# Bias and peak subtraction of a softmax moved to TensorE, with exponentials straight from PSUM

**Trace summary.** One profiled execution on the slowest core, in us unless ns is written; L12 is line 12 of the kernel. 1 busy time (PEld: TensorE's weight loads), 2 busy tenths in 40 slices (PEclk: granted clock), 3 DMA queues, 4 the chain that ended last, 5 costly groups with the idle time before them and its releaser, 6 DMA issues.

```text
span 127.8 us, 4987 instructions
## 1 busy us (share of the span) xinstructions
PE 101.2 (79%) x2140; PEld 77.3 (60%) x2140; DVE 101.1 (79%) x286; ACT 69.8 (55%) x136; POOL 57.7 (45%) x83
## 2 busy tenths in 40 slices
PE   0027962899959989988999999868589679999990
PEld 0014742578745868865777487555366558678990
DVE  3987449699998798995999799999999869756121
ACT  4010420135994839889943980876566727597520
POOL 1820957479734194442346205602200304619990
PEclk9999999559999999999999999999968977999999
DMA  2699993000000000000000000000000000000014
GB/s 55 153 369 300 310 396 136 0 5 5 5 0 5 5 0 5 3 5 5 0 5 0 5 0 0 5 0 5 5 0 5 5 5 0 5 3 0 5 41 123
DMA packets 3760, 6.33 MB, mean 50 GB/s; under 512 B 746, under 2 KB 2826, under 8 KB 3738
## 3 DMA queue, kind: packets, MB, share of 16 engines
q1 hardware_dynamic: 3592, 5.92, 13.7%
q10 hardware_dynamic: 146, 0.09, 0.3%
HBM read 5.48 MB, written 0.52 MB: 47 GB/s over the span
## 4 chain that ended last, share of the span: by engine, by line
DVE 45%; PE 32%; issue 8%; DMA 7%; POOL 3%; ACT 1%; ACTq 0%; DVEq 0%; POOLq 0%
PE ps L717 7%; DMA expert_sb<-in_consts 6%; DVE stats L839 5%; DVE ks L914 5%; PE ps L724 4%; DVE norm L849 4%; PE ps L683 4%; DVE peak L937 3%; PE ps L708 3%; DVE sc L945 3%; POOL rstd L384 3%; DVE pt L957 3%; DVE mv L842 2%; PE ps L655 2%; DVE sc L926 2%
## 5 line engine op out<-in xcount | busy, mean ns | idle before, releaser
L384 POOL TENSOR_TENSOR rstd<-rstd,half_pow 128x2 f32<-128x2 f32 x20 | 14.4, 721 | 53.5 <-DVE rstd L844 53.2
L717 PE MATMUL ps<-feat,w_sb 128*128 128x256 f32 x64 | 18.7, 402 | 0.3 <-ACT feat L508 0.3
L724 PE MATMUL ps<-w_sb,ks 128*128 128x128 f32 x128 | 17.3, 279 | 0.1
L724 PEld LDWEIGHTS ps<-w_sb,ks 128*128 128x128 f32 x128 | 16.3, 192 | 1.6 <-ACT ks L554 0.5
L554 ACT ACTIVATE ks<-ps,cols_sb 128x256 f32<-128x256 f32 x32 | 13.3, 476 | 5.7 <-PE ps L717 5.6
L533 ACT COPY vs<-ps 32x256 f32<-32x256 f32 x32 | 11.6, 362 | 1.7 <-PE ps L655 1.1
L717 PEld LDWEIGHTS ps<-feat,w_sb 128*128 128x128 f32 x64 | 11.0, 199 | 1.6 <-ACT feat L508 0.6
L683 PE MATMUL ps<-ks,qT 32*32 32x128 f32 x512 | 10.3, 288 | 0.5 <-issue 0.5
L914 DVE SCALAR_TENSOR_TENSOR ks<-ps,cols_sb,const_sb 128x1024 f32<-128x1024 f32 x8 | 10.2, 1274 | 0.2 <-PE ps L641 0.2
L540 ACT ACTIVATE sc<-sc 128x1024 f32<-128x1024 f32 x8 | 8.4, 1056 | 3.3 <-DVE sc L952 2.6
L957 DVE STREAM_TRANSPOSE pt<-sc 128x1024 f32<-128x1024 f32 x8 | 9.9, 1233 | 0.0
(11 more groups left out here) (123 smaller groups left out, 235.5 us busy)
## 6 DMA issues: line engine op xcount, KB each, us to landing
bias<-in_fside SPq DMA_DIRECT2D x4, 512.0 KB, 7.8
w_sb<-in_w SPq DMA_DIRECT2D x2, 832.0 KB, 8.2
xin<-in_x SPq DMA_DIRECT2D x4, 128.0 KB, 5.8
out<-post SPq DMA_DIRECT2D x4, 128.0 KB, 1.9
rows_sb<-in_rows SPq DMA_DIRECT2D x1, 448.0 KB, 6.7
const_sb<-in_consts SPq DMA_DIRECT2D x1, 164.5 KB, 2.3
wada_sb<-in_w_ada SPq DMA_DIRECT2D x1, 128.0 KB, 2.8
rows_sb<-in_rows SPq DMA_DIRECT2D x1, 128.0 KB, 3.7
```

The source lines that it names most:

```text
L384: pool.tensor_tensor(rstd[c][:, :], rstd[c][:, :], half_pow[:, :], ALU.pow).then_inc(scale_made[c], 1)
L717: pe.matmul(slot(c, i), wf1[layer][:, i * P:(i + 1) * P], feat[c][:, :], start=True, stop=True).then_inc(ffn1_made[c], 1)
L724: last = pe.matmul(slot(c, 0)[:, t * D:(t + 1) * D], act[c][:, i, t * P:(t + 1) * P], wf2[layer][:, i, :], start=(i == 0), stop=(i == FC - 1))
```

**Starting point.**

| what | value |
|---|---|
| time, median of 2 runs | 130.82 us (128.86 to 132.78) |
| the profiled execution: its time, its span | 129.69 us, 127.8 us |
| TensorE matmul busy | 101.2 us, 79% |
| VectorE busy | 101.1 us, 79% |
| ScalarE busy | 69.8 us, 55% |
| GpSimd busy | 57.7 us, 45% |
| chain that ended last | VectorE 45%, TensorE 32% |
| mean granted TensorE clock | 0.946 of full speed |

**Task.**

```python
def _L1_cond_ref(...):
    ...
    x = _ln(src) * (1.0 + scale) + shift
    ...
    scores = jnp.einsum('bhqd,bhkd->bhqk', q / math.sqrt(HEAD_DIM), k)
    scores = scores + attention_bias
    scores = jnp.where(src_mask, -jnp.inf, scores.astype(jnp.float32))
    probs = jax.nn.softmax(scores, axis=-1).astype(v.dtype)
    ctx = jnp.einsum('bhqk,bhkd->bhqd', probs, v)
    ...
def _L3_cond_ref(...):
    ...
    scores = jnp.einsum('bhqd,bhkd->bhqk', Q, K) / np.sqrt(D_HEAD)
    scores = jnp.where(causal, scores, -jnp.inf)
    attn = jax.nn.softmax(scores, axis=-1)
    ...
x = _L0_cond_ref(x, condB_theta, condB_phi)
x = _L1_cond_ref(x, ...)
x = _L2_cond_ref(x, itok_B_0_15, ...)
x = _L3_cond_ref(x, condB_gatescore, ...)
```

**Change tried.** TensorE now adds the bias of layer 1: a product of the identity with the bias, 128x128 by 512 columns for each of a chunk's two banks, opens the accumulation, and the mask and the scores follow on it. The peaks are taken from PSUM, negated, for each bank by itself, and TensorE adds them to the scores in PSUM as one more product with the identity (`shift`), in both layers. ScalarE takes the exponential straight from PSUM into SBUF, one instruction for each bank, and VectorE transposes each bank by itself. The bias additions and subtractions of VectorE and GpSimd are gone. All four lists of steps are new. `project_v`, which writes into the first bank, now waits for the first bank's exponentials.

```diff
 ORDER = {
     "PE": """
-        ada10 ada12 bv_out10 transposes_in10 project_k10 project_q10 ada11 scores10 transposes_in11
-        project_k11 project_q11 project_v10 choose_experts00 scores11 transposes_in12 row_sums10 context10
-        project_k12 project_q12 project_v11 attn_out10 scores12 ada13 row_sums11 transposes_mid10 context11
...
+        bv_out10 ada10 ada11 transposes_in10 ada12 project_k10 project_q10 transposes_in11 choose_experts00
+        project_k11 scores10 transposes_in12 ada13 project_q11 project_k12 project_q12 shift_a10 shift_b10
+        scores12 row_sums10 project_v10 scores11 context10 transposes_in13 shift_a11 shift_b11 project_k13
+        shift_a12 shift_b12 project_q13 attn_out10 project_v11 row_sums11 project_v12 scores13
+        transposes_mid10 context11 row_sums12 context12 ffn_in_010 attn_out11 ffn_in_110 ffn_in_210
...
     "DVE": """
-        rotate_sines10 rotate10 ada_scale00 ada_rows00 stats_in10 modulate10 out_bias10 one_hot_domains00
-        stats_in11 spread_k10 small_operands00 modulate11 add_bias10 peaks10 stats_in12 subtract_a10
-        spread_k11 modulate12 transpose_probs10 add_bias11 peaks11 normalise10 subtract_a11 spread_k12
...
+        rotate_sines10 rotate10 ada_scale00 stats_in10 ada_rows00 small_operands00 out_bias10
+        one_hot_domains00 modulate10 stats_in11 modulate11 stats_in12 spread_k10 modulate12 spread_k11
+        peaks_a10 stats_in13 peaks_b10 spread_k12 transpose_a10 transpose_b10 peaks_a12 modulate13 peaks_b12
+        peaks_a11 peaks_b11 normalise10 transpose_a11 transpose_b11 transpose_a12 spread_k13 middle10
+        transpose_b12 norm_mid10 normalise11 peaks_a13 peaks_b13 normalise12 middle11 middle12 norm_mid11
...
         BANK = HB // 2
-
-
-        SOFTMAX_STEPS = {1: 5, 3: 4}
+        banks = [(0, BANK), (BANK, HB)]
+
 
...
-            def subtract_b(layer, c):
-
-                pool.wait_ge(softmax_steps[c], 4)
-                pool.tensor_tensor(rows_of(sc, c, BANK), rows_of(sc, c, BANK), peaks(c, BANK),
-                                   ALU.subtract).then_inc(subtracted[c], 1)
...
-            def exps(layer, c):
+            def exps(layer, c, i):
+                b0, b1 = banks[i]
                 log_exp_tables()
-                sca.wait_ge(softmax_steps[c], upto(layer, SOFTMAX_STEPS[layer], SOFTMAX_STEPS[1]))
-                if layer == 1:
-                    sca.wait_ge(subtracted[c], 1)
-                sca.activation(rows_of(sc, c), rows_of(sc, c), ACT.Exp).then_inc(exped[c], 1)
+                sca.wait_ge(shifted[c], upto(layer, i + 1, 2))
+                sca.activation(rows_of(sc, c, b0, b1), score_rows(c, b0, b1), ACT.Exp).then_inc(exped[c], 1)
 
...
             def project_v(layer, c):
 
 
-                pe.wait_ge(softmax_steps[c], 1 if layer == 1 else upto(3, 3, SOFTMAX_STEPS[1]))
+                pe.wait_ge(exped[c], upto(layer, 1, 2))
...
                 pe.wait_ge(q_copied[c], upto(layer, 1, 1))
                 if layer == 1:
                     pe.wait_ge(mask_scaled[c], 2)
+                if layer == 1:
+                    pe.wait_ge(bias_in[c], 16)
+                    for bank in range(2):
+                        b0 = c * HB + bank * BANK
+                        pe.matmul(ps[c][:, bank * BANK * P:(bank + 1) * BANK * P], ident,
+                                  bias[:, b0:b0 + BANK].rearrange("p b j s -> p (b j s)"), start=True, stop=False)
                 for bank in range(2):
                     if layer == 1:
                         b0 = c * HB + bank * BANK
...
                         g = group_in(quadrant, bank)
                         rows_g, rows_out = slice(g * 32, (g + 1) * 32), slice(quadrant * 32, (quadrant + 1) * 32)
                         pe.matmul(ps[c][rows_out, bank * BANK * P:(bank + 1) * BANK * P], ident_b[rows_g, rows_g],
-                                  masks[rows_g], start=True, stop=False)
+                                  masks[rows_g], start=(layer == 3), stop=False)
...
+            def shift(layer, c, i):
+
+                b0, b1 = banks[i]
+                pe.wait_ge(peaks_made[c], upto(layer, i + 1, 2))
+                pe.matmul(ps[c][:, b0 * P:b1 * P], ident, peaks(c, b0, b1), start=False, stop=True,
+                          skip_group_check=True).then_inc(shifted[c], 1)
+
             def row_sums(layer, c):
 
-                pe.wait_ge(prob_T[c], upto(layer, 1, 1))
+                pe.wait_ge(prob_T[c], upto(layer, 2, 2))
...
-            banks = [(0, BANK), (BANK, HB)]
-
-            def add_bias(layer, c):
-
-                dve.wait_ge(bias_in[c], 16)
-                for i, (b0, b1) in enumerate(banks):
-                    dve.wait_ge(scored[c], i + 1)
-                    dve.tensor_tensor(rows_of(sc, c, b0, b1), score_rows(c, b0, b1),
-                                      bias[:, c * HB + b0:c * HB + b1].rearrange("p b j s -> p (b j) s"),
-                                      ALU.add).then_inc(softmax_steps[c], 1)
-
-            def peaks_of(layer, c):
-
-                for i, (b0, b1) in enumerate(banks):
-                    if layer == 1:
-                        dve.wait_ge(softmax_steps[c], i + 1)
-                    else:
-                        dve.wait_ge(scored[c], upto(3, i + 1, 2))
-                    dve.tensor_reduce(peak[c][:, b0:b1, :].rearrange("p b j -> p (b j)"),
-                                      rows_of(sc, c, b0, b1) if layer == 1 else score_rows(c, b0, b1), AX.X,
-                                      ALU.max).then_inc(softmax_steps[c], 1)
-
-            def subtract_a(layer, c):
-
-                bank = banks[0]
-                dve.wait_ge(softmax_steps[c], 3 if layer == 1 else upto(3, 1, SOFTMAX_STEPS[1]))
-                dve.tensor_tensor(rows_of(sc, c, *bank), rows_of(sc, c, *bank) if layer == 1 else score_rows(c, *bank),
-                                  peaks(c, *bank), ALU.subtract).then_inc(softmax_steps[c], 1)
-
-            def subtract_b(layer, c):
-
-                bank = banks[1]
-                dve.wait_ge(softmax_steps[c], upto(3, 2, SOFTMAX_STEPS[1]))
-                dve.tensor_tensor(rows_of(sc, c, *bank), score_rows(c, *bank), peaks(c, *bank),
-                                  ALU.subtract).then_inc(softmax_steps[c], 1)
-
-            def transpose_probs(layer, c):
-                dve.wait_ge(exped[c], upto(layer, 1, 1))
-                dve.transpose(pt[c][:, :, :, :].rearrange("p b j s -> p (b j s)"),
-                              sc[c][:, :, :, :].rearrange("p b j s -> p (b j s)")).then_inc(prob_T[c], 1)
+            def peaks_of(layer, c, i):
+
+                b0, b1 = banks[i]
+                dve.wait_ge(scored[c], upto(layer, i + 1, 2))
+                dve.tensor_reduce(peak[c][:, b0:b1, :].rearrange("p b j -> p (b j)"), score_rows(c, b0, b1), AX.X,
+                                  ALU.max, negate=True).then_inc(peaks_made[c], 1)
+
+            def transpose_probs(layer, c, i):
+                b0, b1 = banks[i]
+                dve.wait_ge(exped[c], upto(layer, i + 1, 2))
+                dve.transpose(pt[c][:, b0:b1].rearrange("p b j s -> p (b j s)"),
+                              sc[c][:, b0:b1].rearrange("p b j s -> p (b j s)")).then_inc(prob_T[c], 1)
 
...
```

More of the change, by code:

```diff
@@ L61 @@
     "PE": """
-        ada10 ada12 bv_out10 transposes_in10 project_k10 project_q10 ada11 scores10 transposes_in11
-        project_k11 project_q11 project_v10 choose_experts00 scores11 transposes_in12 row_sums10 context10
-        project_k12 project_q12 project_v11 attn_out10 scores12 ada13 row_sums11 transposes_mid10 context11
-        ffn_in_010 attn_out11 ffn_in_110 transposes_in13 ffn_in_210 ffn_in_310 project_k13 ffn_out_a10
-        transposes_mid11 project_q13 ffn_out_b10 ffn_in_011 ffn_in_111 ffn_in_211 ffn_in_311 scores13
@@ L67 @@
[L67 to L81, removed]
-    "DVE": """
-        rotate_sines10 rotate10 ada_scale00 ada_rows00 stats_in10 modulate10 out_bias10 one_hot_domains00
-        stats_in11 spread_k10 small_operands00 modulate11 add_bias10 peaks10 stats_in12 subtract_a10
-        spread_k11 modulate12 transpose_probs10 add_bias11 peaks11 normalise10 subtract_a11 spread_k12
[L86 to L96, removed]
@@ L97 @@
-    "ACT": """
[L98 to L107, removed]
@@ L108 @@
-    "POOL": """
[L109 to L117, removed]
+        bv_out10 ada10 ada11 transposes_in10 ada12 project_k10 project_q10 transposes_in11 choose_experts00
@@ new lines @@
+        project_k11 scores10 transposes_in12 ada13 project_q11 project_k12 project_q12 shift_a10 shift_b10
+        scores12 row_sums10 project_v10 scores11 context10 transposes_in13 shift_a11 shift_b11 project_k13
+        shift_a12 shift_b12 project_q13 attn_out10 project_v11 row_sums11 project_v12 scores13
+        transposes_mid10 context11 row_sums12 context12 ffn_in_010 attn_out11 ffn_in_110 ffn_in_210
+        ffn_in_310 attn_out12 shift_a13 ffn_out_a10 ffn_out_b10 ffn_out_c10 transposes_mid11 shift_b13
```

(67 more changed lines are left out.)

**Forecast.** TensorE was to replace VectorE as the limit: 101 us of work at some 93% use takes 109, plus 15 ahead, 3 for the last store and 3 for the start, a span of 130; predicted 132 us, 126 to 139.

**Effect.** Slower: a run takes 3.2% more time than it did.

The changed kernel takes 135.26 us (median of 11 runs, 132.57 to 138.24), the kernel before 130.01 us beside it: 1.032 of before, 95% interval 1.023 to 1.042, so it is slower by about 4.2 us. So differences are taken from ratios, and the trace is used for what waits for what.

A forecast was written before the change was run, and what follows sets the result against it.

The forecast's parts named there:

- The price of a product: On TensorE, each added f32 product over 512 columns takes about 0.86 us, the 24 together 20.6 us.
- The limit passes to TensorE: Between about 20 and 110 us VectorE sets the pace before; with the added products TensorE becomes the limit.
- How much of it lies on the path: TensorE's work after the change, 96 to 106 us, taken as 101 us at some 93% use, takes 109 us.
- The start: One-hot steps ahead of the first modulation wait for the expert load, landing at 17.7 us; 3 us charged.
- The relief of VectorE: Bias additions and subtractions leave VectorE, 14.7 us; the peaks stay, the transposes become sixteen of half size.
- ScalarE's halved exponentials: ScalarE pays for eight more issues, perhaps 1.5 us, with room for it.
- The way to the other side: Half-bank softmax shortens chunk latency, products fill TensorE's bubbles, half of VectorE's 14.7 us returns: 125.5 us; faster 0.30.

**Why the prediction was right in its outcome and not in all its terms.**

It forecast 132 us beside the 130.82 us of before, slower by 0.9%, with TensorE as the new limit. The kernel takes 135.3 us at the median and is slower by 3.2% (2.3 to 4.2%). The direction and the mechanism are as forecast. That the sum came so near is in part luck, as the terms below show.

- **Main cause.** The 24 added f32 products hold 20.7 us of TensorE's chain. Without them, all else and the lists kept, the kernel takes 122.9 us, 0.946 of before; with them 1.032. They cost 11.3 us, and the relief of VectorE together with the new lists returns 7.1 us (0.054 x 130). The difference, 4.2 us, is the loss. This is the price of the products in the kernel as it stands; it does not say that the same work is cheaper elsewhere on these lists (see the lists, below).
- **The price of a product** was forecast as 0.86 us, 20.6 us for all, from a pair of records of half that width. The chain shows 1.72 us for a chunk's pair at the full clock. Right.
- **The limit passes to TensorE.** Forecast and shown: the chain that ended last is 66% TensorE after 32% before, VectorE's busy time falls from 101.1 to 88.9 us, and TensorE's records hold 8.6 to 10 of every 10 us from 30 to 120 us. That VectorE set the pace before, at some 93% use, was a little high: it was busy 93% of 30 to 100 us, but 90% of the 20 to 110 us named.
- **How much of it lies on the path.** The forecast put 101 us of true work into a TensorE used at 93%, 109 us, with no separate account by stage. No run measures the 101 us and the 93% apart, so that their quotient came near may be luck. The runs do give the stages: the eight bias products cost nearly their length (without them 6.6 of 6.9 us come off, give or take 2), the sixteen shifts less than half (bf16 products of 0.21 us save 4.7 of about 10 us, and taking the shifts out altogether, on top of the bias products, saves 4.7 us too, of 13.8). With cheap shifts VectorE is again busy 9.7 to 9.9 of 10 us in the third layer, and between the layers, from 69 to 88 us, the chain runs mostly through VectorE's and GpSimd's norms, where the products cost nothing that the stages show (28.4 us with them, 28.7 without).
- **The start** is the step that the runs do not bear out. The prediction charged 3 us for putting the one-hot steps, which wait for the expert load, ahead of the first modulation. The delay is there: the first transposes begin at 20.06 us, after 15.35 us in the trace of before. But with the modulation moved ahead again the kernel takes 136.0 us, 1.048 of before, and not some 3 us less than 135.3. In the trace of that run TensorE starts early, waits, and runs at the 1.2 GHz level through most of 20 to 31 us (granted clock 0.53 from 24 to 31 us, against 0.99 from 24 to 70 us in the changed kernel's trace), where the 3.5 us won are lost again. Its other executions show a higher mean clock, 0.975 for 0.957, and are no faster, so the clock is not shown to be the reason. The delay is real, and taking it away is not worth the 3 us; why, stays open. The sum put 109 us of TensorE's stretch behind 18 us of start, a span of 130 us; in the trace, whose span is 134.3 us, the stretch takes 110.9 us, from 20.06 to 130.94 us.
- **The relief of VectorE** was put at 14.7 us; its busy time falls by 12.2. Sixteen half transposes take 11.1 us for 9.9 and the peaks 10.5 for 10.2, which is 1.5 of the 2.5 us between; the rest is spread over smaller groups. ScalarE's halved exponentials take 9.5 us for 8.4, 1.1 us more where 1.5 was forecast.
- **The way to the other side** had half of VectorE's time coming back and TensorE's bubbles taking the products. Without the products 7.1 us came back, VectorE's relief and the new lists together, which is about that half; but TensorE's gaps and waits took only 9 of the products' 20.6 us.
- **The lists** alone do not explain the loss. With the additions and subtractions back on VectorE, the new lists take 139.6 us, 1.078 of before: there they cost 17.2 us, more than TensorE's products with their 11.3. With the new arithmetic on the old lists it is about 149 us. Each arithmetic is faster on the lists made for it. On the new lists the move itself is a gain of 4%, though with GpSimd's share put on VectorE as well; the old pair is better than the new one. So the loss belongs to arithmetic and lists together, and the runs do not divide it between them. Whether another list makes the new arithmetic the faster was not tried, nor was it shown how the 7.1 us divide between VectorE's relief and the lists.

The Trainium skill, in "FP8 and Floating Point Precision" (section "TensorE Precision Notes"), says that true f32 takes four passes through the array. The traces agree: 0.86 us for the f32 shift, 0.21 us for the bf16 one, at the same shape.

**What to carry to other kernels.**

Before elementwise work moves to TensorE, price it as products in their own type and lay that beside TensorE's free time stage by stage: here 14.7 us of VectorE work became 20.6 us of f32 products, 11.3 of which stayed on the path. A shift that only guards an exponential need not be f32, since one value for the whole row cancels in the softmax: in bf16 the step was four times as short and took the kernel from 1.032 back to 0.996 of before (0.989 to 1.004), level with it. And judge a move together with its order of steps: the same arithmetic ranged from 135 to 149 us over two lists.

**What the runs showed of the hardware.**

**The granted clock of the same steps differs between executions.** In the changed kernel TensorE waits 5.0 us, from 15.1 to 20.06 us; the granted clock falls within that wait, stands at 0.50 from 20 to 24 us, the 1.2 GHz level, and is near 1.00 afterwards. With 3.5 us of work moved ahead of a second wait it falls in that wait and stays low to about 31 us. The Trainium skill ("TensorE: Matmul & The Clock Gate", section "What's actually happening") says that the throttled state is the default and that activity releases it. These two traces agree in that the level falls in the wait and rises while TensorE works. Two others do not show it so simply: without the products the clock stays at 1.00 through a wait of 3.5 us that ends at 18.16 us, and with the bf16 shifts it falls a second time, to 0.50 from 26 to 28 us, while TensorE's records fill the window. So a wait and a slow stretch go together in some of these executions and not in all.

```profile
16.00:18.00 2.00, 0.00 (x0) 0.00 (x0) 1.93 (x7) 0.00 (x0) 1.69 (x4) 1.00 1.05 416
```

```profile
26.00:28.00 2.00, 2.00 (x3) 0.34 (x1) 0.54 (x1) 0.74 (x2) 2.00 (x3) 0.50 0.00 0
```

The first window is of the kernel without products, the second of the one with bf16 shifts.

**Of two subtractions in SBUF at once on VectorE and GpSimd, the one that starts second takes longer.** In the kernel before, VectorE's four half subtractions in SBUF took 1.05 us in the mean, but no single one did: two took 1.43 us and two 0.68 us. Both long ones began 0.17 us behind GpSimd's other half, which took its 1.05 us. Where VectorE began first, at 49.14 us, it took 0.68 us and GpSimd 1.43 us. With GpSimd's halves given to VectorE, the same instruction took 0.69 us all eight times.

```profile
34.20 1.05 POOL L426 TENSOR_TENSOR sc<-sc,peak 128x512 f32<-128x512 f32 x1 [0.56 <-DVE peak L937]
34.37 1.43 DVE L945 TENSOR_TENSOR sc<-sc,peak 128x512 f32<-128x512 f32 x1
...
49.14 0.68 DVE L945 TENSOR_TENSOR sc<-sc,peak 128x512 f32<-128x512 f32 x1
49.30 1.43 POOL L426 TENSOR_TENSOR sc<-sc,peak 128x512 f32<-128x512 f32 x1 [1.34 <-DVE peak L937]
```

```profile
L936 DVE TENSOR_TENSOR sc<-sc,peak 128x512 f32<-128x512 f32 x8 | 5.5, 691 | 0.3
```

The first fence is the timeline of the kernel before, the second the group of the kernel with the arithmetic back on VectorE.
